# Film stage with its outer norms one group later, and products into an unused PSUM bank

**Profiler page.** How to read it: one execution, slowest core, us unless ns; L and a number is a source line. 1 busy time by engine, 2 the same in 40 slices (tenths; PEclk the granted TensorE clock), 3 DMA queues, 4 the chain that set the end, 5 groups by cost and what they waited for, 6 DMA issues and landing times. The chain is left out here.

```text
span 2070.8 us, 36406 instructions; the slowest of 8 cores (2013.7 to 2070.8 us)
## 1 busy us (share of the span) xinstructions
PE 1451.7 (70%) x12492; PEld 1142.6 (55%) x12492; DVE 1269.7 (61%) x4529; ACT 791.4 (38%) x2205; POOL 766.9 (37%) x1084
## 2 busy tenths in 40 slices
PE   5989965777766664964639988844944665678668
PEld 4777754555544453942327766644933554556446
DVE  2568778999935744859954666654827544343432
ACT  2545544555533311632324444432711052322332
POOL 1689864766644513532320221224550100110300
PEclk9999975777767766978757899856967786877779
DMA  3000003210040041320003000076320002003000
GB/s 85 2 2 2 3 4 87 68 27 8 5 116 1 1 41 30 53 59 8 13 3 107 8 7 8 4 77 77 75 66 6 1 10 93 11 13 100 1 1 6
DMA packets 90390, 66.67 MB, mean 32 GB/s; under 512 B 28360, under 2 KB 84160, under 8 KB 89952
## 3 DMA queue, kind: packets, MB, share of 16 engines
q1 hardware_dynamic: 82160, 51.57, 11.7%
q0 software_dynamic: 5168, 11.91, 3.0%
q10 hardware_dynamic: 2880, 0.86, 0.2%
HBM read 52.49 MB, written 11.83 MB: 31 GB/s over the span
## 5 line engine op out<-in xcount | busy, mean ns | idle before, releaser
L3232 DVE MATCH_REPLACE8 topk_W<-topk_m,topk_W 128x120 f32<-128x120 f32 x384 | 98.3, 267 | 0.0
L1326 DVE TENSOR_REDUCE L0self_mpad<-L0self_bank 128x8 f32<-128x1024 f32 x64 | 75.4, 1219 | 28.6 <-PE L0self_bank L1155 28.6
L452 POOL TENSOR_TENSOR L1x_ss<-L1x_ss,neghalf 128x2 f32<-128x2 f32 x32 | 22.6, 707 | 177.3 <-DVE L1x_ss L834 177.3
L1263 ACT ACTIVATE L0self_PT<-L0self_bank 128x1024 f32<-128x1024 f32 x64 | 65.5, 1024 | 44.5 <-PE L0self_bank L1170 44.5
L3226 DVE MAX8 topk_m<-topk_W 128x8 f32<-128x120 f32 x384 | 79.7, 269 | 0.0
L505 PE MATMUL L1x_bank<-L1x_q,L1x_k 32*120 32x128 f32 x1024 | 79.4, 301 | 0.0
L1170 PE MATMUL L0self_bank<-L0self_mT,L0self_sel 32*128 32x128 f32 x1024 | 77.9, 292 | 0.8 <-DVE L0self_mT L1341 0.4
L1170 PEld LDWEIGHTS L0self_bank<-L0self_mT,L0self_sel 32*128 32x128 f32 x1024 | 65.3, 194 | 14.1 <-ACT L0self_mT L1276 6.9
L505 PEld LDWEIGHTS L1x_bank<-L1x_q,L1x_k 32*120 32x120 f32 x1024 | 66.4, 196 | 11.0 <-issue 3.7
L689 ACT ACTIVATE L1x_PT<-L1x_bank 120x1024 f32<-120x1024 f32 x64 | 62.2, 1025 | 8.2 <-PE L1x_bank L505 8.2
L2037 POOL DMA_INDIRECT L0ffn_xb<-L0ffn_rows,L0ffn_source x39 | 38.7, 991 | 68.4 <-DVE L0ffn_source L2324 41.7
(11 more groups left out here) (854 smaller groups left out, 4836.7 us busy)
## 6 DMA issues: line engine op xcount, KB each, us to landing
toeplitz<-s4d_kernel SPq DMA_DIRECT2D x8, 1024.0 KB, 5.7
L2experts_table<-in_L_experts SPq DMA_DIRECT2D x8, 514.5 KB, 9.2
L3experts_table<-in_L_experts SPq DMA_DIRECT2D x8, 514.5 KB, 10.7
L0ffn_W<-in_L_experts_w SPq DMA_DIRECT2D x1, 4096.0 KB
L1ffn_W<-in_L_experts_w SPq DMA_DIRECT2D x1, 4096.0 KB
L0ffn_finished<-L0ffn_z SPq DMA_DIRECT2D x9, 256.0 KB
L1ffn_finished<-L1ffn_z SPq DMA_DIRECT2D x9, 256.0 KB
L0ffn_rows<-X SPq DMA_DIRECT2D x1, 2048.0 KB, 23.0
```

The costliest lines, as they stand in the source:

```text
L1263: act.activation(PTs[n % 2][:, own], scores[:, own, :].rearrange("k j (c t) -> k j c t", t=T), ACT.Exp, scale=-scale).then_inc(P_ready[hal ...
L1326: dve.tensor_reduce(mpad[half][:, own, 0:4], scores[:, own, :].rearrange("t j (c k) -> t j c k", k=T), AX.X, ALU.max).then_inc(max_ready[h ...
L3232: dve.match_replace(W[:, h, :], m8[n % 2][:, q, h, :], W[:, h, :] if q else scores[:, h, :], TAKEN).then_inc(R.taken, 1)
```

**Timings so far.**

| what | value |
|---|---|
| median of 3 runs | 2068.04 us (2062.58 to 2080.35) |
| the profiled execution's own time | 2072.51 us |
| span of its slowest core | 2070.8 us |
| busy in the span: PE / DVE / ACT / POOL | 70% / 61% / 38% / 37% |
| granted TensorE clock of that core, mean | 0.788 |

**Reference program.**

```python
# the end of _L0_xattn_ref: the Film stage
y = y * (1.0 + mod_gate * scale_out) + mod_gate * shift_out
xt = x_text + y
h = layernorm(xt, g_ffn, b_ffn)
h = gelu(h @ W1 + b1) @ W2 + b2
return layernorm(xt + h, g_norm_out, b_norm_out)
...
# _L0_ffn_ref (and _L1_ffn_ref, with a norm ahead and relu): one of 8 experts for each row
idx = jnp.argmax(gates, axis=1)
h = gelu(jnp.einsum('td,edf->etf', x, w1) + b1[:, None, :])
y = jnp.einsum('etf,efd->etd', h, w2) + b2[:, None, :]
out = jnp.take_along_axis(y, idx[None, :, None], axis=0)[0] * scores
...
# _L2_attn_ref: attention over the batch axis
qkv = (jnp.einsum('sbe,fe->sbf', x, in_proj_weight) + in_proj_bias) * gamma
attn = jax.nn.softmax(jnp.where(causal, q @ k.T, -inf), axis=-1)
out = attn @ v
```

**Change tried.** In the Film stage the DVE loop takes `add_ffn`, `outer` and `normed` of a group one pass later, with one pass more in all, and POOL's loop follows. A new function issues products of the identity with itself, 128 x 512, into a PSUM bank that nothing uses at that time: 4 and 2 around the first transposes of batch attention, 6 or 10 ahead of the experts' first block.

```diff
+    def keep_busy(self, pe, into, count):
+
+        rows = self.ident[:].unsqueeze(1).to_broadcast([128, 4, 128])
+        for _ in range(count):
+            pe.matmul(into[:, 0:512].rearrange("p (a d) -> p a d", a=4), self.ident[:], rows, start=True, stop=True)
...
+            idle = op[:].rearrange("t q d -> t (q d)")
+            core.keep_busy(pe, idle, 4)
             turn(0)
+            core.keep_busy(pe, idle, 2)
             for g in range(GROUPS):
...
+            core.keep_busy(pe, py[1], 6 if first else 10)
             pe.wait_ge(R.split, 4)
             turn_block(0)
...
-            for i in range(GROUPS + 3):
+            for i in range(GROUPS + 4):
...
-                if 0 <= i - 2 < GROUPS:
-                    power(1, i - 2)
                 if 0 <= i - 3 < GROUPS:
-                    power(2, i - 3)
+                    power(1, i - 3)
+                if 0 <= i - 4 < GROUPS:
+                    power(2, i - 4)
...
-            for i in range(GROUPS + 3):
+            for i in range(GROUPS + 4):
                 if i < GROUPS:
                     modulate(i)
+                if 0 <= i - 4 < GROUPS:
+                    normed(i - 4)
                 if 0 <= i - 3 < GROUPS:
-                    normed(i - 3)
+                    outer(i - 3)
                 if 0 <= i - 2 < GROUPS:
-                    outer(i - 2)
-                if 0 <= i - 1 < GROUPS:
-                    add_ffn(i - 1)
+                    add_ffn(i - 2)
```

**After the run.** The edit saved 0.95% of the run time.

The changed kernel took 2055.09 us, the median of 20 runs, and the kernel before 2070.86 us in its 20. Some executions of either kernel fall into a second, slower state, and the ratio is taken over the others, so it is not the quotient of these medians: it is 0.9905, with a 95% interval of 0.9877 to 0.9933. That is about 20 us less (0.0095 x 2070.86), between 14 and 25.

What follows compares the result with a forecast made beforehand. It took no Film engine to be full, the loop between PE and DVE setting the pace. From 2068 us it took 22 for Film and added 2 for the products: 2048 us, range 2036 to 2062.

Steps and rivals of the forecast that it cites:

- this mechanism: Film stage: `modulate` follows `add_ffn` of two groups earlier, which waits for PE; ACT idles 3.51 us, PE 5.93 us.
- The Film term: Film stage: with `add_ffn` one group later, six groups gain 3.6 us each, 22 us in all.
- The bound: Film stage: a group shortens until DVE binds at about 11 us of work and 1 us of waits.
- The products' term: First experts, second experts and batch attention: all the added products together cost plus 2 us.
- one reason given: Batch attention: DVE sits idle for 23.33 us and starts when the gathers are through, whatever PE's clock.
- The strongest way to the other side: Film gains few us; half-clock products cost 11 us in first experts, 8 beyond second experts' wait: about 2083 us.

Runs made afterwards that it cites:

- The products alone: The changed kernel with its added products kept but the Film loops as before the change: ratio 1.0026 to the kernel before, interval 0.9964 to 1.0088.
- the Film loops alone: The changed kernel without the added products, its Film loops as changed: ratio 0.9887 to the kernel before, interval 0.9809 to 0.9965.

**Why the prediction was right on the total and off in two of its terms.**

The total was forecast at 2048 us, 20 less than before, and 2055.09 us was measured; the ratio of 0.9905 (0.9877 to 0.9933) is again about 20 us less. Two terms of the sum were off, in opposite directions: the Film stage gave 27 us and not 22, and about 7 us went missing outside it and not 2. That the total came out so near is luck in part, as the two errors cancel. In what follows, the late die is the one whose four cores take 23 to 30 us longer in batch attention than those of the other, the early die; there is one in every profile, and it sets the kernel's time.

**The main cause is the order of DVE's work in the Film stage.** Before, DVE took a group's `modulate` behind the `add_ffn` of an earlier one, which had to wait for PE. So ACT got its shifts late and stood idle for 3.51 us before the norms, and PE for 5.93 us before the transposes. With `add_ffn` one group later ACT's idle time is gone and PE's is 2.31 us. The stage went from 133.4 to 136.5 us to 107.4 to 107.9 on the eight cores, 27 us less in the mean. It did the same without any product (107.0 and 107.6, means of the two dies). With the outer norms alone moved, and `add_ffn` left in its place, it stayed at 134 us with both waits unchanged. The forecast had this mechanism; only its size was off.

**The Film term was too small: 22 us forecast, 27 measured.** The forecast took 3.6 us out of each of six groups. The tile view of the changed kernel gives the starts of the eight `add_ffn` (minimum, median and maximum duration in ns, then first and last start):

```profile
L3637 DVE TENSOR_TENSOR Y<-filmffn_py,FO x8: 678/692/692, 629.6 to 705.6; 128x512 f32<-128x512 f32 x8
```

That is 76.0 us from the first to the eighth; before it was 103.3 (634.5 to 737.8). The last step was about 9 us both times, so the other six took 66.9 us instead of 94.2: 11.15 each instead of 15.7, 4.55 less. The bound had been named (DVE at about 12 us a group, 11.79 measured in a full pass), but the sum went by ACT's idle time of 3.51 us. It left out that PE also came back to nearly the full clock (granted 0.97 for 0.83; a group's transposes took 0.66 us for 1.11), so that ACT's idle time was not all that PE's loop could lose, and that the first and last of these six passes carry less DVE work (10.6 and 9.2 us, beside four of 11.8).

**The products' term was too small as well, if they are what took it: plus 2 us forecast, about 7 missing.** 27 us were gained in one stage and 20 (14 to 25) in the kernel. The forecast said that the products of the first experts would be covered by a later wait of ACT. On the cores of the late die that is what the traces show: the stage takes 98 to 103 us with no product, 100 to 102 with six and 103 with eighteen. On the early die the price is seen: on core 5 the six take 7.63 us, ahead of a first transpose that had no wait for rows, and eighteen end that stage 10.3 us later than six.

Two accounts of the missing 7 us are left. The first is the products. Tripling them all cost 0.8% (ratio 0.9987, 0.9945 to 1.0029, against 0.9905), about 17 us for 44, and so 0.39 each; at that rate the 22 of the change cost some 8 us. This is an estimate from two ratios with intervals of 6 and 9 us to either side, and the rate need not hold for the 22: in the second experts the ten end 7.16 us before the first rows' transposes on the slowest core, where the thirty leave no wait at all. The products alone (ratio 1.0026, 0.9964 to 1.0088) do not contradict it. The second account is the second experts: on the late die they took 113.5 us with the change and 101.7 before, but also 116.4 with the Film loops alone and 111.9 with only the outer norms moved, both without a product, though in another set of runs, in which these experts' first rows came later throughout. No run separates the two accounts: that the products take back the 7 us on the slowest core is possible, and not shown.

**In the second experts and batch attention the products lay in waits, as forecast, but one reason given holds only for some cores.** The forecast had DVE start in batch attention when the gathers are through, whatever PE's clock. With the change DVE started its first products on the late die 2.5 to 16.8 us after the last gather had been issued, and tripled products, with q at the full clock, did not shorten the late die's stretch (91.6 us against 92.8). On the early die DVE started 18 to 22 us before the last gather was issued. Before the change only two cores of the late die started after it, the slowest among them (23.33 us of idle time, ended by no instruction that the profile names); the other six started 14 to 18 us before it.

**The strongest way to the other side did not come.** It asked for a Film gain of a few microseconds together with products in full sight. The products were partly in sight; the Film gain was not small.

**What to carry to other kernels.**

In a software pipeline, look in an engine's program for the step that waits for another engine and stands ahead of the step that feeds that engine: moving the waiter one pass later can be worth more than all its work, here 27 us for a change of order. Price such a move by the engine that binds next, pass by pass, with the clock that PE will then have, and not by the one idle time that it removes. Work that is issued only to hold PE's clock belongs where a wait is longer than it on the cores that finish last, and right up to the work that is to gain: 4.76 us of idle time behind the last two products left q's products nearly as slow as before on the slowest core (1.79 us against 1.92). And a faster product buys nothing where another engine is what the stage waits for: with q at 1.06 us on all eight cores batch attention took no less time.

**What the runs showed of the hardware.**

**Products right ahead of q raised the clock under q; with idle time between, it fell again.** On core 5, of the early die, the rows of batch attention came soon after the products. The timeline of the changed kernel there, and below it that of the kernel with all products tripled on its slowest core, read

```profile
1492.77 0.95 PE L1491 MATMUL L2self_tp<-ident,X 128*128 128x128 f32 x4 [0.30 <-DMA X<-L1ffn_finished,place]
1493.55 1.06 PE L1507 MATMUL L2self_qp<-L2self_w,L2self_xT 128*128 128x128 f32 x8
...
1529.15 0.60 PE L1491 MATMUL L2self_tp<-ident,X 128*128 128x128 f32 x4
1529.59 1.06 PE L1507 MATMUL L2self_qp<-L2self_w,L2self_xT 128*128 128x128 f32 x8
```

Over core 5's q the granted clock was 1.00, the full 2.4 GHz; over the 1.79 us of core 1 it was 0.54, nearly the lower level of 1.2 GHz. In the changed kernel the other seven cores needed 1.79 to 1.92 us for the same products, behind 3.65 to 5.89 us of idle time after the last two. With the products tripled no idle time was left, and q took 1.06 us on all eight cores; without products it took 1.91 to 1.92 on all eight.

**On one die the other engines crawl while gathers are issued, and after.** In all six profiles the cores of one die start DVE's first products of batch attention 7 to 37 us after the first k products on PE, those of the other die 1 to 2 us after. On the late die PE's products come one by one while POOL issues the gathers, and the profile shows neither waiting for another engine or for data; core 1 of the changed kernel:

```profile
1537.72 0.37 PE L1515 MATMUL L2self_kp<-L2self_w,L2self_xT 128*128 128x128 f32 x1 [3.07 <-issue]
1537.93 0.95 POOL L145 DMA_INDIRECT X<-L1ffn_finished,place  x1 [0.27 <-issue]
...
1541.13 0.37 PE L1515 MATMUL L2self_kp<-L2self_w,L2self_xT 128*128 128x128 f32 x1 [3.04 <-issue]
...
1546.35 0.69 DVE L1583 TENSOR_TENSOR L2self_q<-L2self_qp,L2self_brow 128x512 f32<-128x512 f32 x1 [41.73 <-remote]
```

"issue" stands where the profile shows nothing that the engine waited for, "remote" where it names no instruction of the core that released it. POOL issued the last gather at 1541.60, and PE's products came one or two at a time until 1558. The early die issued as many gathers in as many us (38 to 39) without this, so issuing them does not explain it by itself. What holds the engines up was not tried. The Trainium skill, "Runtime: NRT & Kernel Launch", section "Instruction fetch mechanics", says that each engine's sequencer fetches its code in blocks through a DMA queue of its own; that these fetches stand behind the gathers' packets here is one possible cause, and no run here shows it.

**Beside POOL's additions DVE's were slower.** The four operations of `outer` that add the residual took 3.17 us beside POOL's additions and 1.14 us at the stage's end, where POOL was idle (changed kernel, core 1):

```profile
659.13 3.17 DVE L3652 SCALAR_TENSOR_TENSOR filmffn_rm<-filmffn_rm,filmffn_rs,FO 128x128 f32<-128x128 f32 x4
...
659.54 1.33 POOL L3545 TENSOR_TENSOR FO<-Y,filmffn_b 128x512 f32<-128x512 f32 x1
660.84 1.31 POOL L3546 TENSOR_TENSOR FO<-X,filmffn_bo 128x512 f32<-128x512 f32 x1
...
712.11 1.14 DVE L3652 SCALAR_TENSOR_TENSOR filmffn_rm<-filmffn_rm,filmffn_rs,FO 128x128 f32<-128x128 f32 x4
```

That is 2.0 us of the 11.79 us that a full pass on DVE takes now. The Trainium skill, "SBUF — State Buffer", section "SBUF: two separate sides", says that DVE and GpSimd share a pair of ports which one instruction holds to its end while the other blocks; on DVE's side this includes instructions with two inputs from SBUF, as here. The 3.17 us agree with that. But the four operations just ahead, with two such inputs as well, took 1.13 us beside POOL's operations on 128x4, no more than alone, and no run took POOL's additions away.
